# Order of work in a selective-scan stage: softplus correction a tile ahead, z before u in the shared bank, dt taken later, and the SiLU block at the eighth decay with a wait of its own

**Trace summary.** The page is one execution under the profiler, slowest core; times in us unless marked ns, Lnnn a source line. Parts: engine busy times, 40 slices in busy tenths (PEclk is TensorE's granted clock), DMA queues, the critical chain, the costliest instruction groups (busy, mean ns, idle before and its releaser), DMA issues. The chain is left out here.

```text
span 2182.9 us, 28861 instructions
## 1 busy us (share of the span) xinstructions
PE 1570.9 (72%) x7776; PEld 1034.5 (47%) x7777; DVE 1358.4 (62%) x1913; ACT 934.6 (43%) x1695; POOL 1171.5 (54%) x980
## 2 busy tenths in 40 slices
PE   6666666666665479999956666666666657299994
PEld 4233333333332379999933333333333324299993
DVE  2877777777777622222245777777777786644443
ACT  5555555555554211111136555555555554011111
POOL 0666666666666044444304666666666673145550
PEclk9777777777776789999978777777777777599996
DMA  4544444444442811111034444444444445111114
GB/s 124 119 110 109 109 109 109 109 109 109 109 109 76 330 35 35 35 36 38 27 114 110 110 110 109 109 109 109 109 109 109 109 109 226 64 42 48 46 46 142
DMA packets 75965, 217.62 MB, mean 100 GB/s; under 512 B 11856, under 2 KB 27408, under 8 KB 72592
## 3 DMA queue, kind: packets, MB, share of 16 engines
q1 hardware_dynamic: 67664, 194.53, 35.1%
q0 software_dynamic: 8256, 22.56, 3.2%
HBM read 178.34 MB, written 38.70 MB: 99 GB/s over the span
## 5 line engine op out<-in xcount | busy, mean ns | idle before, releaser
L671 POOL TENSOR_TENSOR L_hc<-L_h,L_cbq 128x768 f32<-128x768 f32 x384 | 697.2, 1817 | 397.2 <-DVE L_h L588 375.3
L490 ACT ACTIVATE ps<-L_dwq,L_negA 128x384 f32<-128x384 f32 x768 | 429.4, 576 | 247.2 <-DVE L_h L588 236.1
L588 DVE TENSOR_TENSOR_SCAN L_h<-ps,L_h,L_dbu 128x384 f32<-128x384 f32 x288 | 276.3, 1001 | 139.1 <-ACT ps L490 139.1
L588 DVE TENSOR_TENSOR_SCAN L_h<-ps,L_carry,L_dbu 128x384 f32<-128x384 f32 x288 | 276.6, 1002 | 113.6 <-ACT ps L490 113.6
L363 PE MATMUL ps<-L_hc,same 128*32 128x384 f32 x1536 | 189.8, 571 | 183.6 <-POOL L_hc L671 183.5
L575 DVE TENSOR_TENSOR L_dbu<-L_dwq,ps 128x768 f32<-128x768 f32 x288 | 270.3, 939 | 26.2 <-DMA L_dwq<-dw_rows 13.2
L323 PE MATMUL ps<-Xn,L_fold 128*128 (+1 forms) x480 | 155.7, 482 | 82.4 <-DVE L_dw L596 82.4
L323 PEld LDWEIGHTS ps<-Xn,L_fold 128*128 128x128 f32 x480 | 133.0, 299 | 149.1 <-issue 132.5
L1150 DVE COPY Xn<-L_w 128x2048 f32 x86 | 107.8, 1256 | 117.1 <-PE ps L1100 108.4
L679 POOL TENSOR_TENSOR L_dbp<-L_dwq,L_cbq 128x768 f32<-128x768 f32 x96 | 174.2, 1814 | 0.0
L363 PEld LDWEIGHTS ps<-L_hc,same 128*32 128x32 f32 x1536 | 32.1, 115 | 290.0 <-POOL L_hc L671 229.6
(11 more groups left out here) (280 smaller groups left out, 2289.4 us busy)
## 6 DMA issues: line engine op xcount, KB each, us to landing
L_dwq<-dw_rows SPq DMA_DIRECT2D x192, 384.0 KB, 6.2
L_cbq<-cb_rows SPq DMA_DIRECT2D x192, 240.0 KB, 9.8
dw_rows<-L_dw SPq DMA_DIRECT2D x48, 384.0 KB, 2.3
L_w<-in_up SPq DMA_DIRECT2D x16, 1024.0 KB, 12.2
L_w<-in_down SPq DMA_DIRECT2D x8, 1024.0 KB, 26.9
tok_rows<-Xn SPq DMA_DIRECT2D x6, 768.0 KB, 13.1
L0s_got<-results SPq DMA_DIRECT2D x18, 256.0 KB, 2.9
L1s_got<-results SPq DMA_DIRECT2D x18, 256.0 KB, 3.1
```

Of the source, the lines that this page charges most:

```text
L490: nc.scalar.activation(da(r, c), dwq[:, r, c % Q, 0, :], ACT.Exp, scale=negA[:, 0, c:c + 1]).then_inc(sem["da"], 1)
L588: nc.vector.tensor_tensor_scan(h[:, c, :], da(t % 2 if isinstance(t, int) else int(slot is None), c), dbu[:, c % 6, :] if k < Q - 1 else d ...
L671: nc.gpsimd.tensor_tensor(hc[:, 2 * j % 8:2 * j % 8 + 2, :], h[:, 2 * j:2 * j + 2, :], spread(cbq[:, r, k, :]), ALU.mult).then_inc(sem["hc ...
```

**Timings so far.**

| | us |
|---|---|
| median of 3 runs | 2186.56 |
| lowest, highest | 2183.92, 2186.86 |
| the profiled execution | 2184.64 |
| its span (first to last instruction) | 2182.9 |
| DVE, PE, POOL, ACT busy in the span | 1358.4, 1570.9, 1171.5, 934.6 |
| mean granted TensorE clock, share of full | 0.807 |

**Computes.**

```python
xz = einsum('bld,ed->ble', seq, in_proj_w)
u, z = split(xz, 2, axis=-1)
u = silu(causal_conv4(u) + conv_b)
dt, Bm, Cm = split(u @ x_proj_w.T, [DT_RANK, DT_RANK + 16], axis=-1)
dt = softplus(dt @ dt_proj_w.T + dt_proj_b)
h = exp(dt_t * A) * h + (dt_t * u_t) * B_t      # for every step t, 16 states
y = (h * C_t).sum(over the 16 states)
y = (y + u * D) * silu(z)
out = y @ out_proj_w.T
```

**Patch.** Five parts, all in the lists of `mamba`:

1. GpSimd does `lost(t+2)` in tile t, between its seventh and eighth `times_c`, and no longer `lost(t+1)` at the head of tile t; `lost(1)` moves ahead of the first tile, in front of the token's small operations.
2. ScalarE does `take_dt(t+1)` after decay 2, not 1.
3. The SiLU block follows decay 7, not 9, with z before u. `silu_u(t+2)` overwrites u of tile t, and so has a wait of its own for a new semaphore that `skip(t)` raises. The softplus steps move from decays 12 to 15 to decays 10 to 13.
4. TensorE's list: `z_in(t+1)` goes up behind `add_log(t+1)`; all ten matmuls of `u_in(t+2)` stand ahead of `spread_b(t, 2)` and `skip(t)`; `project_dt(t+2)` and `project_bc(t+2)` go up behind `spread_b(t+1, 0)`; `project_out(t-1)` goes down behind `sum_y(t, 1)`, with a wait for `take_bc(t+2)`.
5. VectorE does `residual(t-1)` after round 6, not 3.

```diff
             def skip(t, r):
                 wait(pe, sem["yz"], t)
-                nc.tensor.matmul(y_ps, diagD[:], u[:, r, :], start=True, stop=False)
+                nc.tensor.matmul(y_ps, diagD[:], u[:, r, :], start=True, stop=False
+                                 ).then_inc(sem["skip"], 1)
...
                 if more:
                     add_relu(t + 1)
                     add_log(t + 1)
+                    pe.wait_ge(sem["bc_out"], t + 2)
+                    wait(pe, sem["res"], t - 1)
+                    z_in(t + 1, img1)
                 if not first:
                     sum_y(t - 1, 1 - r, Q - 1)
+                if more == 2:
+                    u_in(t + 2, img2, range(5))
                 spread_b(t, r, 2)
-                if more == 2:
-                    u_in(t + 2, img2, (0, 1))
-                if not first:
-                    if more:
-                        pe.wait_ge(sem["bc_out"], t + 2)
-                    else:
-                        pe.wait_ge(sem["zs"], t + 1)
-                    project_out(t - 1)
                 skip(t, r)
-                if more == 2:
-                    u_in(t + 2, img2, (2, 3, 4))
                 sum_y(t, r, 0)
                 if more:
                     spread_b(t + 1, 1 - r, 0)
-                    wait(pe, sem["bc_out"], t + 2)
-                    wait(pe, sem["res"], t)
-                    z_in(t + 1, img1)
-                sum_y(t, r, 1)
-                if more:
-                    spread_b(t + 1, 1 - r, 1)
                 if more == 2:
                     project_dt(t + 2, r)
                     pe.wait_ge(sem["zs"], t + 2)
                     project_bc(t + 2, r)
+                sum_y(t, r, 1)
+                if not first:
+                    if more == 2:
+                        pe.wait_ge(sem["bc_out"], t + 3)
+                    elif more:
+                        pe.wait_ge(sem["zs"], t + 2)
+                    else:
+                        pe.wait_ge(sem["res"], t - 1)
+                    project_out(t - 1)
+                if more:
+                    spread_b(t + 1, 1 - r, 1)
                 sum_y(t, r, 2)
...
             def silu_u(t, r):
                 act.wait_ge(sem["u_in"], t + 1)
+                wait(act, sem["skip"], t - 1)
...
                     decay(t, r, p, c)
-                    if c == 1 and more:
+                    if c == 2 and more:
                         take_dt(t + 1, [(s_dw_row[r], 16 * (p + 1))])
+                    if c == 7 and more:
+                        nc.scalar.preload_act_table_set(SILU)
+                        silu_z(t + 1, 1 - r)
+                        if more == 2:
+                            silu_u(t + 2, r)
+                        nc.scalar.preload_act_table_set(EXP_LN)
...
-                    if c == 9:
-                        nc.scalar.preload_act_table_set(SILU)
-                        silu_u(t + 2, r)
-                        silu_z(t + 1, 1 - r)
-                        nc.scalar.preload_act_table_set(EXP_LN)
-                    if c == 12:
+                    if c == 10:
                         dt_head(t + 2)
-                    if c == 13:
+                    if c == 11:
                         steps(t + 2)[2]()
                         take_bc(t + 2, [(s_cb_row[1 - r], 16 * (p + 1 + r))])
-                    if c == 14:
+                    if c == 12:
                         steps(t + 2)[3]()
-                    if c == 15:
+                    if c == 13:
                         steps(t + 2)[4]()
                         steps(t + 2)[5]()
...
-                        if j == 3:
+                        if j == 6:
                             residual(t - 1)
...
             lost(0)
+            lost(1)
...
             def tile(t, r, p, last):
-                if not last:
-                    lost(t + 1)
                 for j in range(N // 2):
                     times_c(t, r, p, j)
                     if j in (1, 2):
                         times_b(t, r, p, j - 1)
+                    if j == 6 and not last:
+                        lost(t + 2)
```

More of the change, by code:

```diff
@@ L258, in mamba @@
         sem = {k: new(f"{L}_{k}") for k in
-               ("u_in z_in u zs bc dt_in bc_out abs relu e f g l lost dt dt_out w b dbu dbu_p da scan carry hc y yz out "
+               ("u_in z_in u zs bc dt_in bc_out abs relu e f g l lost dt dt_out w b dbu dbu_p da scan carry hc skip y yz out "
                 "res").split()}
@@ L530, in tile @@
                     decay(t, r, p, c)
-                    if c == 1 and more:
+                    if c == 2 and more:
                         take_dt(t + 1, [(s_dw_row[r], 16 * (p + 1))])
+                    if c == 7 and more:
[4 more added lines that the diff above has]
+                        nc.scalar.preload_act_table_set(EXP_LN)
                     if more != 2:
-                        if c == 9 and more:
-                            nc.scalar.preload_act_table_set(SILU)
-                            silu_z(t + 1, 1 - r)
-                            nc.scalar.preload_act_table_set(EXP_LN)
                         continue
-                    if c == 9:
-                        nc.scalar.preload_act_table_set(SILU)
-                        silu_u(t + 2, r)
-                        silu_z(t + 1, 1 - r)
-                        nc.scalar.preload_act_table_set(EXP_LN)
-                    if c == 12:
+                    if c == 10:
                         dt_head(t + 2)
-                    if c == 13:
+                    if c == 11:
                         steps(t + 2)[2]()
                         take_bc(t + 2, [(s_cb_row[1 - r], 16 * (p + 1 + r))])
-                    if c == 14:
+                    if c == 12:
                         steps(t + 2)[3]()
-                    if c == 15:
+                    if c == 13:
                         steps(t + 2)[4]()
@@ L706, in tile @@
                         times_b(t, r, p, j - 1)
+                    if j == 6 and not last:
+                        lost(t + 2)
             def pair(p):
-                tile(2 * p, 0, p, False)
-                tile(2 * p + 1, 1, p, isinstance(p, int) and p == NT // 2 - 1)
+                last = isinstance(p, int) and p == NT // 2 - 1
+                tile(2 * p, 0, p, last)
+                tile(2 * p + 1, 1, p, last)
             tile_pairs(pool, pair)
```

**Effect.** Faster: a run takes 7.1% less time than it did.

The changed kernel takes 2029.3 us, the median of 4 runs (2028.09 to 2032.25), against 2186.03 us for the kernel before beside it (4 runs). The ratio is 0.9286 with a 95% interval of 0.927 to 0.9302: 7.1% faster, and 4.3 us above the predicted 2025. The profiled execution took 2030.33 us with a span of 2028.6; the mean granted clock rose from 0.807 to 0.831 of full.

A forecast was written before the change was run, and what follows sets the result against it. DVE with ACT's stalls was taken as the path. 253.9 us of stalls go and 92 come back (2.0 in 46 tiles): 2184.64 less 162 is 2023, the median 1.9 above, 2025 us; range 1950 to 2085.

The forecast's parts named there:

- The first stall: DVE's wait ahead of scan 2, as take_dt stands behind the third softplus term; 1.32 us per tile, taken as all gone.
- T: The end of times_u in a tile, from which the prediction measures its times.
- the slow level: PE at 1.2 GHz after idling: u_in's ten matmuls took 3.51 us there, 1.89 us at 2.4 GHz.
- u_in, spread_b, skip in one line: On PE, DVE and ACT both wait for this line's end; u_in and spread_b slow, then 2.4 GHz: stall 1.88 us.
- Two waits side by side: Mid-tile, DVE's wait for spread_b(t, 2) and ACT's for skip ahead of scan 8 overlap: T+8.50 against T+8.46.
- the sign named for it: In the profile after, DVE's total wait for decays was to be near 90 us, not 254.
- The table load: In ACT's SiLU block, a load takes 1.28 us with no drain behind it; rival of dearer loads: 2143, 4%.
- PE stays fast: Rival: u_in and the line behind it run at full clock; 0.5 us per tile, 1955, 15%.
- take_dt does not come free: Rival: project_out and a sum_y ahead of PE's softplus terms may eat the 2.6 us gained; 2085, 12%.
- PE as the bound: Rival: the clock does not come back, PE needs 28 us per tile at 1.2 GHz; 2227, 5%.
- Late project_out: PE's project_out waits for take_bc, done about 5.3 after decay 8; DVE asks at 6.4: costs nothing, cover 1.1 us.
- Transfers: None added; dt's store and loads after times_u stay hidden, by 2.4 us in the sum, 0.8 with PE all fast.

The follow-up runs named there:

- e4: Changed kernel with part 1 alone undone: lost(t+1) back at the head of POOL's tile t, take_dt still after decay 2; 1982.96 us.
- e3: Changed kernel with parts 1 and 2 undone: lost(t+1) back at the head of tile t, take_dt back after decay 1; 2067.84 us.
- e2: Changed kernel plus twelve unneeded matmuls per tile in PE's gap ahead of u_in, with gate waiting for them; 1953.62 us.
- e5: Changed kernel with part 2 alone undone: take_dt back after decay 1, lost still a tile ahead; 2029.36 us.
- e6: Changed kernel with the SiLU block back after decay 9 (z still first) and the softplus steps after decays 12 to 15; 2109.01 us.
- e12: Changed kernel with spread_b(t, 2) ahead of u_in, lost(t+1) back at the head of tile t, and take_dt after decay 3; 1955.03 us.
- e8: Changed kernel with z_in back behind spread_b(t+1, 0) on PE, the block still z first; 2135.52 us.
- e1: Changed kernel with spread_b(t, 2) moved ahead of u_in on PE; 1963.07 us.

**Why the prediction was right, point by point.**

- **What bounds it.** Right. DVE with its stalls was the path: its two stalls fell by 165.5 us and the Mamba stages by 160.7.
- **The first stall.** Its size was right (59.8 measured when undone, 60.7 forecast), and it went. But the step "I take the whole first stall as gone" was incomplete: what takes it away also puts PE's waiting into one piece ahead of `u_in`. Part 1 as placed here costs 46 us net, since the later `take_dt` alone takes away most of the stall (17.8 us are left in e4, 59.8 in e3). The prediction had the gap in its own text ("some 4 us before T") and used it to choose the slow level; it did not ask which part had made the gap.
- **u_in, spread_b, skip in one line.** Right, and nearly in size. From T, `u_in` starts at 0.37 as forecast and takes 3.35 to the next step (forecast 3.30); `spread_b`'s step takes 1.28 (1.27). DVE starts 0.25 us after that step, at T+5.25, where the forecast had T+4.94 and no time from PE to DVE. Scan 8 starts at T+8.87, forecast T+8.50. The stall is thus some 0.3 us larger than forecast, but it occurs in 42 tiles, not 46: in a layer of 24 tiles the last two have no `u_in` (the forecast took off only one), and in one more `u_in` ran at 2.4 GHz. So 88.4 us stand against 92; the two misses go opposite ways, and that the sum comes so near is in part luck.
- **Two waits side by side.** Right: `silu_u` ends its wait at T+6.02, and the decay for scan 8 starts at 352.90, 0.90 us ahead of the scan: just in time. Only the sign named for it was off: it was to be DVE's total wait for decays that stands near 90 us, and the profile books 83.6 us on `spread_b` and 4.8 on the decays. The 4.8 us also hold all that the earlier softplus steps cost, forecast at 0.06 per tile.
- **The table load.** Right. `silu_z` starts 1.29 us after one load's start, a decay 1.30 us after the other's. The drain that the Trainium skill gives a switch (ScalarE: Activation LUTs, What ACT_TABLE_LOAD costs) shows in neither load, so the measurement decides.
- **The rivals.** "PE stays fast" was put at 0.5 us per tile and 1955; e2 makes exactly this case and measures 1953.6. "take_dt does not come free" did not happen: e5 shows that its place no longer matters. PE as the bound did not happen, since the clock comes back within the line of work: 0.93 in the window from 350.
- **Late project_out.** Costed at nothing, with 1.1 us of cover, and it is nothing (3.6 us in all). e6 shows the cover gone: 39.5 us. The forecast's 5.3 us to its end are 0.3 more than the two terms named for it (3.74 and 1.28), which only makes the cover larger.
- **Transfers.** Right: DVE waits 4.1 us for dwq's DMA in the whole span, in two waits (13.2 before).
- **Outside the stage.** Not forecast: 6.4 us in two expert stretches at a lower granted clock. It need not come from the change. From the last scan of one Mamba stage to the first of the next, and from the last one to the end, the fourteen traces take 843.4 us (before) to 849.7 (after, and e6) in all, with 843.7 in e12 and 844.0 in e8; the expert code is the same in all of them. What sets it in one execution stays open. 2184.64 less 160.7 plus 6.4 is the 2030.3 of the profiled execution; the two misses, 1.3 and 6.4 us, are what separates it from the forecast's 2023.

Not tried, each by itself: `residual`'s round, `u_in` in one piece, and the places of `project_out`, `project_dt` and `project_bc`.

**What to carry to other kernels.**

When a step is taken off PE's path, look at where PE's waiting goes: idle time joined into one piece right ahead of a burst that two engines wait for made that burst almost twice as long here. Two pieces are no cure by themselves: in e4 the burst kept the fast clock in 33 of 44 tiles, in e3, with two longer pieces, in 3. Price a burst at both levels of the clock, look at the granted clock of the window in which it starts, and try work that nobody needs in the gap as the cheapest test. A part can be worth less than nothing inside a change that wins 7%, so undo each part by itself.

**What was not expected of the hardware.**

The fall of the clock in 42 of 44 tiles costs 76 us of 2029 (e2). Twelve useless matmuls per tile, 2.94 us of PE, win 1.7 us per tile, since they run while PE would stand still.

Idle time ahead of a burst does not by itself tell the clock that it will find. `u_in` ran at 1.2 GHz behind 2.67 us of idling before the change, behind 4.40 us after it, and behind 1.24 us in the tile of e3, where PE had idled 3.48 us a little earlier; at 2.4 GHz behind 2.45 us in one tile of e1; and in e4 the term behind 2.94 us ran at 2.4 GHz (0.91 us for a pair). The granted clock has to be read in each tile.
